# A two-layer graph network kernel: layer 1's products of a pair of groups in one piece ahead of the next pair's first sums

### What does this kernel compute?

```python
def _L1_gnn_ref(x, weight, w_comp, h_bias, loop_weight, norm, src, dst, etypes):
    W_rel = jnp.einsum('rb,bio->rio', w_comp, weight)          # 64 x 128 x 128 from 16 bases
    h_all = jnp.einsum('ni,rio->nro', x, W_rel)
    msg = h_all[src, etypes] * norm
    agg = jax.ops.segment_sum(msg, dst, num_segments=x.shape[0])
    out = agg + h_bias + x @ loop_weight
    return jax.nn.relu(out)
...
x = _layernorm(x + _L0_gnn_ref(x, ..., edge_index, edge_type_8), axis=-1)
x = _layernorm(x + _L1_gnn_ref(x, ..., src, dst, edge_type_64), axis=-1)
```

### What was edited?

In layer 1's fast path, the even group of a pair (`s == 0`) now does both halves of the products of the pair before ahead of its own sums. Before, the first half stood behind the even group's sums and the second behind the odd group's. In groups that carry node work (`within`) nothing is changed: there both halves stay behind the node work of the odd group. Layer 0, and the products of the last pair, stay as they were.

```diff
@@ step(g, s4, q, within) of TensorE @@
                         if has_unit(l, q):
                             unit_step(g, s4, q, within)
                             return
+                        if l and s == 0 and not within and not (known(k) and k == 0):
+                            for part in range(2):
+                                products(k - 1, part)
                         sums(g, s4, q)
                         if l and not (known(g) and g >= groups - 2):
                             spread_types(g + 2, s, k + 1)
@@
                             if s:
                                 for part in range(2):
                                     products(k - 1, part)
-                        elif l and not (known(k) and k == 0):
-                            products(k - 1, s)
```

### What does the profiler show before the change?

How to read it: one execution, slowest core, us unless ns; L and a number is a source line. 1 busy time by engine, 2 the same in 40 slices (tenths; PEclk the granted TensorE clock), 3 DMA queues, 4 the chain that set the end, 5 groups by cost and what they waited for, 6 DMA issues and landing times.

```text
span 3642.3 us, 72350 instructions
## 1 busy us (share of the span) xinstructions
PE 2935.2 (81%) x21820; PEld 2263.8 (62%) x22121; DVE 1803.2 (50%) x4399; ACT 776.2 (21%) x2050; POOL 2707.0 (74%) x2861
## 2 busy tenths in 40 slices
PE   5589989898998898968777777777777778787787
PEld 3566666666665666646666666666666666666666
DVE  5466767676776767753333333333333333333333
ACT  1233333333333333321111111111111111111111
POOL 6777777777777777757777777777777777777775
PEclk7699999999999999977777777787777776767777
DMA  6221222222222212212222222222222222222221
GB/s 168 76 54 52 59 59 56 57 59 60 56 56 60 59 53 59 59 50 54 54 53 53 59 53 60 56 56 59 53 59 53 59 56 56 59 53 56 56 59 48
DMA packets 144279, 216.29 MB, mean 59 GB/s; under 512 B 49239, under 2 KB 97795, under 8 KB 144077
## 3 DMA queue, kind: packets, MB, share of 16 engines
q0 software_dynamic: 91136, 186.83, 19.6%
q10 hardware_dynamic: 33900, 16.84, 1.6%
q1 hardware_dynamic: 19040, 9.93, 1.0%
HBM read 205.71 MB, written 10.89 MB: 59 GB/s over the span
## 4 chain that ended last, share of the span: by engine, by line
POOL 37%; PE 31%; issue 21%; DVE 6%; DMA 3%; DVEq 1%; ACT 0%; POOLq 0%; ACTq 0%
POOL rows L548 37%; PE bank L982 9%; PE bank L1030 7%; PE bank L1042 4%; PE bank L1067 3%; DMA rows<-x,index 2%; PE bank L1080 2%; DVE rank_hot L1599 1%; PE bank L1018 1%; DVE agg L1528 1%; DMA rows<-x_dram,index 1%; DVEq L1504 1%; PE bank L1006 1%; DVE deg L1808 1%; PE bank L1236 0%
## 5 line engine op out<-in xcount | busy, mean ns | idle before, releaser
L548 POOL DMA_INDIRECT rows<-x,index x1612 | 1521.5, 944 | 523.9 <-issue 483.8
L548 POOL DMA_INDIRECT rows<-x_dram,index x1236 | 1176.2, 952 | 387.3 <-issue 354.8
L982 PE MATMUL bank<-sel,rows 128*128 128x128 f32 (+1 forms) x5696 | 974.9, 343 | 435.5 <-DMA rows<-x,index 319.2
L982 PEld LDWEIGHTS bank<-sel,rows 128*128 128x128 f32 x5696 | 928.5, 253 | 561.4 <-issue 555.0
L1455 DVE TENSOR_SCALAR type_hot<-bank,lane_f 128x512 bf16<-128x512 f32 x404 | 284.4, 746 | 795.0 <-PE bank L917 795.0
L1080 PEld LDWEIGHTS bank<-win_sb,w 128*128 128x128 f32 x3200 | 488.6, 242 | 120.8 <-issue 120.8
L569 ACT CAST index<-src_col 128x4 uint32 (+1 forms) x718 | 137.9, 193 | 1923.5 <-PE bank L982 1918.7
L1080 PE MATMUL bank<-win_sb,w 128*128 128x96 f32 x3200 | 523.8, 332 | 12.0 <-DVE y L1827 12.0
L1030 PE MATMUL bank<-early,spot 128*128 128x384 bf16 x2303 | 471.8, 329 | 0.3 <-DVE spot L1612 0.3
L1612 DVE TENSOR_TENSOR spot<-bank,place 128x1024 bf16<-128x1024 f32 (+1 forms) x329 | 357.6, 1087 | 133.2 <-PE bank L1018 129.7
L1042 PE MATMUL bank<-unit_sel,unit_x 128*128 128x320 bf16 x1833 | 352.1, 301 | 34.0 <-issue 25.3
(11 more groups left out here) (186 smaller groups left out, 1796.7 us busy)
## 6 DMA issues: line engine op xcount, KB each, us to landing
rows<-x,index POOLq DMA_INDIRECT x1612
rows<-x_dram,index POOLq DMA_INDIRECT x1236
type_row<-type_lin SPq DMA_DIRECT2D x202, 2.0 KB
x_key<-x_dram SPq DMA_DIRECT2D x1, 3120.0 KB
x_in<-x_dram ACTq DMA_DIRECT2D x12, 256.0 KB
spot<-x_key ACTq DMA_DIRECT2D x12, 256.0 KB, 3.3
x<-y_out ACTq DMA_DIRECT2D x12, 256.0 KB, 2.4
x_in<-x ACTq DMA_DIRECT2D x12, 256.0 KB
```

The costliest lines, as they stand in the source:

```text
L548: gp.indirect_dma_start(rows[slot][:, i, :], None, table, bass.IndirectOffsetOnAxis(index[slot][:, i:i + 1], 0)).then_inc(rows_landed[l][s ...
L982: ins = pe.matmul(win_ps[s][:, bass.ds(firsts[i] * r, SPAN * r)], rows[slot][:, i, :], sel[s][:, i * SPAN * r:(i + 1) * SPAN * r], start=F ...
```

### How long did it take before?

| | value |
|---|---|
| time, median of 3 | 3641.59 us |
| profiled execution: its time, its span | 3644.06 us, 3642.3 us |
| busy over the span: TensorE, VectorE, ScalarE, GpSimd | 81%, 50%, 21%, 74% |
| 2300 to 2600 us (layer 1): TensorE, VectorE, GpSimd busy | 224.21, 107.74, 226.73 us of 300 |
| granted clock in that stretch | 0.78 |
| share of GpSimd's gathers in the chain that ended last | 37% |
| half of a pair's products, as seen in layer 1 | 2.02 us or 3.73 us |
| coefficients of one group; clearing of a window | 0.83 us; 0.63 us (low clock) |

### What did the forecast say?

GpSimd's gathers, not TensorE, were taken to set layer 1's end. The sum was 3641.6 + 1 (quads with node work) - 0.6 = 3642 us, range 3636 to 3650.

### Did it help?

Change in run time: +0.42%.

The changed kernel takes 3659.72 us (median of 5 runs, 3656.59 to 3662.91) against 3642.23 us of the kernel before in the same comparison: ratio 1.0042, 95% interval 1.0031 to 1.0054, 17.5 us slower. The profiled executions differ by 15.5 us of span.

The account below looks back on a forecast made before the run.

Parts of the forecast that it names:

- GpSimd's gathers set the end of layer 1: Layer 1: GpSimd, not TensorE, sets the end; 1612 gathers, one every 1.251 us, each taking 0.944 us.
- the some 10 us of the forecast: Layer 1's gather stream: of 2015 us only about 10 were lost to waits, bounding what a new TensorE order can win.
- ordinary pairs have room for the new order: Layer 1's pairs of groups: TensorE, called busy for 78%, has room within GpSimd's 20.0 us per pair, so gathers continue without gaps.
- the one-hot types' 1.41 us: Between spread of types and coefficients, nothing hides VectorE's 1.41 us any more, twice a pair.
- the term for the quads with node work: Two whole pieces of products in a row: later sums at two or three places add 0 to 10 us; put at +1.
- earlier products would let the node work start earlier: In quads with node work: earlier products may start node work earlier and take away gaps, before 0.66 + 1.58 us.
- The tail: The 24 us behind the last gather: loses half a piece of products (2.0 us), starts sums later; -2 to +1 us.
- The strongest way to a slower kernel: TensorE at low clock throughout: 23 us a pair against 20.0, ending near 3900 us; any slower result got 14%.

### Why was the prediction wrong?

The forecast was no change, 3642 us with a range of 3636 to 3650; the kernel took 3659.72 us.

- **That GpSimd's gathers set the end of layer 1** was right. The 1612 gathers kept their 0.944 us each, and of 15.5 us of longer span in the profiled executions 14.1 us are the longer time from the first gather to the last. The waits in the kernel before were less than the some 10 us of the forecast, though: the gaps add up to 3.8 us. The Trainium skill (Perfetto Trace Analysis, section "DMA Instruction — SWDGE (GPSIMD)") says that the profiled end of such an instruction is the end of the descriptors' generation, not of the transfer. The trace agrees: in ordinary pairs of the kernel before, the sums that wait for rows begin 1.7 us after the end of the last gather's record.
- **That ordinary pairs have room for the new order** held as far as it went: with the old order put back only in the eleven pairs behind node work, the kernel took 3644.54 us against 3643.84 (ratio 1.0002). The reason given had a misreading in it: TensorE was called busy for 78% of that stretch, but 0.78 is its granted clock, and its busy share is 75% (224.21 of 300 us). The room got smaller than was said, though. The forecast saw the one-hot types' 1.41 us open up, but not that the products now also wait for VectorE's adds of the pair before, which stand behind those types in its order: 77.0 us in 83 waits. Worked out from the starts in the traces, in the quads without node work (the pairs directly behind it aside) the odd groups' sums begin 3.2 us after the end of their last gather (median), against 1.7 us before, the even ones 7.7 against 1.8 us. With the old order put back only behind node work these are 1.8 and 6.2 us: the new order of ordinary pairs makes their even groups late, where it does no harm, and the lateness of their odd groups is carried over from the places with node work.
- **The failed step is the term for the quads with node work**, put at +1 us: 3 to 5 us of later sums at two or three of the eleven places behind such a quad (four groups), less a gain from node work that starts earlier. The delay was right on average only: the odd group's sums behind node work come 3.3 us later, but between 0.2 and 7.6 us place by place. And the count was wrong. The gathers of the group two later use the same row buffer and wait until half of the odd group has been summed: in these traces GpSimd stalls where the odd group's sums behind node work begin more than about 7 us after that group's last gather. In the kernel before three of the eleven places stood near that point (8.6 and 8.7 us, which stalled, and 7.1 us), as many as the forecast counted; the other eight stood at 1.6 to 3.2 us. Five of these eight were delayed by 3.9 to 7.6 us and crossed it as well, so that eight places of eleven stall now. Behind quad 10 the delay was 7.6 us: some 5.0 us of it is a whole piece of products at the low clock (7.06 us) where half a piece at the high clock stood (2.02 us), and 1.4 us is the wait for VectorE's adds. The gaps grew from 3.8 to 18.3 us, which accounts for 14.4 of the 15.5 us of longer span. In about half of the late places a second gap of 1.6 us beyond the usual stands in front of the very next gather, which the forecast had seen once in the kernel before and had not multiplied.
- **That earlier products would let the node work start earlier** and take gaps away did not come true: the node work's first transposes waited 35.7 us for VectorE's adds over the eleven places, against 22.3 us before, and VectorE still does them behind its one-hot types.
- **The tail** behind the last gather was put at -2 to +1 us; it did not change (24.3 us before, 24.4 us now, from the start of that gather).
- **The strongest way to a slower kernel**, a low clock in all pairs with an end near 3900 us, did not happen: from 2300 to 2600 us the granted clock is 0.75, against 0.78 before, and GpSimd is busy for 224.9 against 226.7 us.

The main cause, then: behind a quad with node work a whole piece of 16 products follows another whole piece before any sums, and its second half, 8 products, makes the odd group's sums too late for GpSimd, whose gathers for the group two later wait for that group's row buffer. Two kernels show it that differ only in where these 8 products stand in eleven pairs: ahead of the even sums, 3663.58 us (ratio 1.0050 to the kernel before on the same chip, 18.3 us of gaps); behind the odd sums, 3646.18 us (0.9997, likewise, 4.6 us of gaps). In both, TensorE's loop is peeled by the quad behind node work, which by itself cost nothing (the kernel before, peeled in this way: ratio 0.9997).

The new order of the other pairs is the second condition. The new order behind node work alone, with all other pairs as before, cost 6.6 us (ratio 1.0019, where peeling alone showed none); with VectorE's adds moved ahead of its types in ordinary pairs, the changed kernel came down from 1.0042 to 1.0013. How the ordinary pairs make the places worse is only partly settled. The changed kernel catches up slowly behind a place: at the next two odd groups its sums still begin, behind quad 10, 5.7 us after the last gather, and with the adds moved 4.2 and 1.8 us; but the later gaps that come from this are only about 1 us in all. The other part seems to be the clock. From the end of the last sums of the quad with node work to the odd group's sums behind it the granted clock, averaged over the eleven places, is 0.78 in the changed kernel, 0.79 in the same with the peeled loop and 0.87 where only the pair behind node work has the new order, and the stretch is 22.3, 22.1 and 20.6 us long. TensorE does the same work in all three and is idle for nearly the same time in it (4.7, 4.8 and 5.0 us), so the shorter stretch goes with the higher clock. Before, with half a piece less in it, the stretch took 18.6 us at 0.80. A low clock there does not cost by itself, though: with the half piece put back behind the odd sums it was 0.77 in a stretch of 20.6 us, and that kernel lost nothing. These are readings of one execution each, and no run set the clock by itself, so the part of the clock is not shown.

The Trainium skill (Perfetto Trace Analysis, section "Matmul Optimizations") advises to execute matmuls back to back in batches, because the power of the engine follows its utilization. One batch in place of two did not bring a better clock at this place: behind quad 10 the batch of both halves took 7.06 us at a granted clock of 0.54. It came behind idle time for rows (4.08 us) and for VectorE (1.02 and 1.44 us); no run here tells whether that idle time set the clock.

### What carries over to other kernels?

- On an engine off the critical path, look not at its mean slack but at the few places where it has least, and price the delay at each of them for the worst case, not the mean: the point of the stall was about 7 us, three of eleven places stood near it, and five more crossed it from 1.6 to 3.2 us, since the delay was 3.3 us on average but up to 7.6 us.
- Work that is deferred past an interruption (here the node work) should not be followed by work that was moved ahead: give the piece behind the interruption an order of its own. With half a piece put back there in eleven pairs the loss was gone (ratio 0.9997 in place of 1.0050).
- When work is moved on one engine, follow the order of the engine that feeds it: here VectorE's adds, left behind its one-hot types, became a wait of TensorE's products, and with the adds moved ahead the ratio fell from 1.0042 to 1.0013.

### What did the runs show of the hardware?

The same products (x32 in the timeline, both halves) took between 3.8 and 7.1 us in these traces: 3.81 us at a granted clock of 1.00, 7.06 us at 0.54. In the kernel with the new order only behind node work, both pieces behind quad 10 ran at a clock of 1.00; the idle time before the sums ahead of them was 0.36 us for rows, where the changed kernel had 4.08 us:

```profile
2050.50 3.78 PE L1091 MATMUL bank<-win_sb,w 128*128 128x96 f32 x32 [1.02 <-DVE y L1844]
...
2056.30 3.81 PE L1091 MATMUL bank<-win_sb,w 128*128 128x96 f32 x32 [1.44 <-DVE agg L1533]
```

The two pieces together took 7.6 us there and 13.05 us in the changed kernel. And the gap of 1.88 us without a named releaser always stood in front of the second gather of the fourth group behind node work, right after a first gather with 0.33 to 4.24 us of idle time before it in place of 0.30; there are late first gathers without such a gap behind them too. It stood four times in the changed kernel, up to four times in the others, and never in the kernel before with its loop peeled at the quad behind node work, which had no late gather; what it is was not found.
